# A decoder layer on eight cores: products on a set buffer at the start, and one half chunk of query weights split in two parts

**Trace summary.** One profiled execution on the slowest core, in us unless ns is written; L12 is line 12 of the kernel. 1 busy time (PEld: TensorE's weight loads), 2 busy tenths in 40 slices (PEclk: granted clock), 3 DMA queues, 4 the chain that ended last, 5 costly groups with the idle time before them and its releaser, 6 DMA issues.

```text
span 202.7 us, 4008 instructions; the slowest of 8 cores (200.8 to 202.7 us)
## 1 busy us (share of the span) xinstructions
PE 191.3 (94%) x1418; PEld 176.8 (87%) x1418; DVE 146.7 (72%) x275; ACT 132.0 (65%) x311; POOL 107.9 (53%) x103
## 2 busy tenths in 40 slices
PE   0699999998999999899999999989999999999994
PEld 0489888897898988788899999989999999999993
DVE  1421959997998765878778767767886986888761
ACT  2346787789969856689799645476764566655430
POOL 2264555944676296554842422657763766777200
DMA  5989995772400000530000089505699999910001
GB/s 86 334 267 359 317 305 131 212 239 110 124 36 0 0 3 0 201 124 3 0 0 3 2 285 273 223 13 186 190 225 413 316 236 318 186 41 26 0 5 52
DMA packets 11077, 29.61 MB, mean 146 GB/s; under 512 B 1264, under 2 KB 5424, under 8 KB 11056
## 3 DMA queue, kind: packets, MB, share of 16 engines
q1 hardware_dynamic: 10912, 29.21, 47.9%
q10 hardware_dynamic: 144, 0.13, 0.2%
HBM read 29.01 MB, written 0.33 MB: 145 GB/s over the span
## 4 chain that ended last, share of the span: by engine, by line
PE 92%; ACT 2%; DVE 2%; DMA 2%; issue 2%; ACTq 0%
PE bank L119 21%; PE bank L120 21%; PE bank L121 21%; PE bank L1093 7%; PE bank L1067 4%; PE bank L1177 3%; PE bank L1107 3%; PE bank L1005 3%; PE bank L1229 2%; DMA s_X<-x 2%; PE bank L1029 1%; ACT s_probs L575 1%; PE bank L961 1%; PE bank L970 1%; PE bank L1280 1%
## 5 line engine op out<-in xcount | busy, mean ns | idle before, releaser
L480 POOL TENSOR_TENSOR s_probs<-s_probs,s_rinv 128x512 f32<-128x512 f32 (+1 forms) x17 | 16.8, 990 | 19.5 <-DVE s_rinv L759 19.4
L486 POOL TENSOR_TENSOR s_item_rstd<-s_sums,s_neghalf 128x4 f32<-128x4 f32 x16 | 16.1, 1010 | 12.7 <-DVE s_sums L787 12.4
L638 ACT ACTIVATE s_silu<-bank 128x512 f32<-128x512 f32 x16 | 9.4, 596 | 18.0 <-PE bank L121 18.0
L119 PE MATMUL bank<-s_wdnH,s_innerL 128*128 128x256 f32 x64 | 18.2, 285 | 0.0
L120 PE MATMUL bank<-s_wdnL,s_innerH 128*128 128x256 f32 x64 | 18.1, 283 | 0.0
L121 PE MATMUL bank<-s_wdnH,s_innerH 128*128 128x256 f32 x64 | 18.1, 283 | 0.0
L853 DVE TENSOR_TENSOR bank<-s_act,s_shares 128x512 f32<-128x512 f32 x13 | 17.1, 1326 | 0.6 <-issue 0.4
L841 DVE TENSOR_TENSOR s_act<-bank,s_silu 128x512 f32<-128x512 f32 x16 | 11.0, 688 | 7.3 <-PE bank L121 7.2
L492 POOL TENSOR_TENSOR s_wgu3L<-s_raw,s_wgu3H 128x512 fp32r<-128x512 f32 x8 | 11.2, 1429 | 7.8 <-ACT s_wgu3H L609 7.8
L552 ACT ACTIVATE s_q<-bank 128x512 f32<-128x512 f32 x16 | 9.6, 599 | 7.4 <-PE bank L1005 2.9
L834 DVE TENSOR_TENSOR s_wdnL<-s_raw,s_wdnH 128x512 fp32r<-128x512 f32 x16 | 13.3, 829 | 1.1 <-ACT s_wdnH L616 1.1
(11 more groups left out here) (248 smaller groups left out, 746.8 us busy)
## 6 DMA issues: line engine op xcount, KB each, us to landing
s_raw<-experts SPq DMA_DIRECT2D x16, 768.0 KB, 13.1
s_stage<-attn SPq DMA_DIRECT2D x16, 512.0 KB, 7.1
s_stage<-fold SPq DMA_DIRECT2D x8, 384.0 KB, 3.5
s_shares<-weight_table SPq DMA_DIRECT2D x8, 384.0 KB, 10.8
s_stage<-attn SPq DMA_DIRECT2D x2, 256.0 KB, 6.2
s_stage<-ctx SPq DMA_DIRECT2D x1, 256.0 KB, 6.0
s_raw<-shared SPq DMA_DIRECT2D x1, 256.0 KB, 11.4
s_shares<-weight_table SPq DMA_DIRECT2D x2, 128.0 KB, 2.9
```

Source lines behind the costliest of these rows:

```text
L119: nc.tensor.matmul(out, ll, rh, start=start, stop=False, skip_group_check=True)
L480: nc.gpsimd.tensor_tensor(probs, probs, unit_slot("rinv", u)[:, heads_of(i)].unsqueeze(2).to_broadcast(list(probs.shape)), ALU.mult).then_ ...
L486: nc.gpsimd.tensor_tensor(item_slot("item_rstd", r), item_slot("sums", r), s["neghalf"][:], ALU.pow).then_inc(sem["item_rstd_ready"], 1)
```

**Timings so far.**

| what | before |
|---|---|
| time, median of 3 | 204.02 us |
| the profiled execution | 204.44 us, span 202.7 us on its slowest core |
| spans of the eight cores | 200.8 to 202.7 us |
| granted TensorE clock, mean of each core | 1.000 |
| TensorE busy | 191.3 us, 94% of the span |
| VectorE, ScalarE, GpSimd busy | 146.7, 132.0, 107.9 us |
| chain that ended last | TensorE 92%, ScalarE 2%, VectorE 2%, DMA 2%, issue 2% |

**Reference program.**

```python
x = x + attn(layernorm(x))            # 16 heads of 128, 4 key heads
x = x + xattn(layernorm(x), context)  # rmsnorm of q and k for each head
x = x + moe(layernorm(x))             # 64 experts, top 8, and one shared expert

# attn, first lines
q_flat = h @ Wq                       # (256 -> 2048)
k_flat, v_flat = h @ Wk, h @ Wv       # (256 -> 512)
gate, delta = q_flat @ Wg, v_flat @ Wd
bias = sigmoid(gate) * delta          # a key takes part only where bias > 0
```

**Change tried.** There are four parts.

- VectorE first sets 256 columns of the buffer `probs0` to 0.75. TensorE multiplies that buffer by itself, twelve times ahead of the first transposes and twice behind them; the results are overwritten unused.
- The second half of the first wq chunk is split, its high part by ScalarE and its low part by VectorE, and query 1 uses the parts like queries 2 to 7. Query 0 stays plain.
- The high parts of the cross query chunks 0 and 1 (`cwq`) stand later in ScalarE's list, and their low parts later in GpSimd's.
- On TensorE `scores(9)` and `turn_item(7)` change places, the first `ups` of the experts is cut in two around `turn_weights(1)`, and `gates(2)` stands behind `share(0)` and `table()`.

```diff
-SPLITS = [c for c in CHUNKS if c[0] not in ("wvT", "fold") and c != ("wq", 0)]
+SPLITS = [c for c in CHUNKS if c[0] not in ("wvT", "fold")]
-LOWS_DVE = [(("wq", 1), 0), (("wq", 2), 0), ...
+LOWS_DVE = [(("wq", 0), 1), (("wq", 1), 0), (("wq", 2), 0), ...
+        def second_query():
+            return stage(("wq", 0))[:, KT * TOK:].rearrange("p (k n) -> p k n", k=KT)
...
 # GpSimd
-                item_norm(1), normalise(3), low("cwq", 0), normalise(4), item_norm(2), low("cwq", 1), normalise(5), norm(2), normalise(6), item_norm(3), normalise(7), ...
+                item_norm(1), normalise(3), normalise(4), item_norm(2), low("cwq", 0), normalise(5), norm(2), normalise(6), item_norm(3), low("cwq", 1), normalise(7), ...
 # ScalarE, high(chunk)
+                    if chunk == ("wq", 0):
+                        nc.scalar.activation(half(split_target(chunk, 0), 1), second_query(), ACT.Copy).then_inc(sem["w_hi"], 1)
+                        return
...
-                whole_rows(), job("rows1", 0), high(("wq", 1)), job("q", 0), ...
+                whole_rows(), job("rows1", 0), high(("wq", 0)), high(("wq", 1)), job("q", 0), ...
-                ... exp(3), high(("cwq", 0)), o_hi(1), ... exp(4), high(("cwq", 1)), job("fold", 5), ... exp(6), squares(3), ...
+                ... exp(3), o_hi(1), ... exp(4), high(("cwq", 0)), job("fold", 5), ... exp(6), high(("cwq", 1)), squares(3), ...
 # VectorE
+                nc.vector.memset(s["probs"][0][:, 0:2, :], 0.75).then_inc(sem["warm_set"], 1)
-                stats(0), ... second_rows(), job("rows1", 0), low("wq", 1), ...
+                stats(0), ... second_rows(), job("rows1", 0), low("wq", 0), low("wq", 1), ...
 # TensorE
+                def warm_up(count):
+                    pe.wait_ge(sem["warm_set"], 1)
+                    for _ in range(count):
+                        nc.tensor.matmul(s_ps[0][:, 0:P], s["probs"][0][:, 0, :], s["probs"][0][:, 1, :], start=True, stop=True, skip_group_check=True)
-                first_rows(0), first_rows(1), whole_query(0), whole_query(1), query(2), ...
+                warm_up(12), first_rows(0), first_rows(1), warm_up(2), whole_query(0), query(1), query(2), ...
-                ... scores(9), turn_item(7)
+                ... turn_item(7), scores(9)
-                whole_half(0, True, 1), whole_half(1, False, 1), ups(1), turn_weights(1), gates(2), share(0), table(), ups(2)
+                whole_half(0, True, 1), whole_half(1, False, 1), ups(1, [0]), turn_weights(1), ups(1, [1]), share(0), table(), gates(2), ups(2)
```

More of the change, by code:

```diff
@@ L57 @@
 STAGED_BEFORE = [STAGE_OF[:c].count(STAGE_OF[c]) for c in range(len(CHUNKS))]
-LOWS_DVE = [(("wq", 1), 0), (("wq", 2), 0), (("wq", 3), 0), (("wk", 0), 0), (("wk", 0), 1), (("wv", 0), 0), (("wo", 0), 0), (("wo", 1), 0),
+LOWS_DVE = [(("wq", 0), 1), (("wq", 1), 0), (("wq", 2), 0), (("wq", 3), 0), (("wk", 0), 0), (("wk", 0), 1), (("wv", 0), 0), (("wo", 0), 0), (("wo", 1), 0),
             (("cwk", 0), 0), (("cwk", 0), 1), (("ctx", 0), 0), (("ctx", 0), 1)]
-LOWS_POOL = [(c, i) for c in SPLITS for i in range(2) if (c, i) not in LOWS_DVE]
+LOWS_POOL = [(c, i) for c in SPLITS for i in range(2) if (c, i) not in LOWS_DVE + [(("wq", 0), 0)]]
 LAST_LOW_DVE = {c: max([LOWS_DVE.index(x) + 1 for x in LOWS_DVE if x[0] == c], default=0) for c in SPLITS}
@@ L224 @@
 SEMAPHORES = """
-x_loaded x1_loaded first_half ident_ones ident_ready wgd_loaded cap_loaded gains_loaded consts_set gain_ready
+x_loaded x1_loaded first_half ident_ones ident_ready warm_set wgd_loaded cap_loaded gains_loaded consts_set gain_ready
 ln_stats ln_mv ln_var ln_rstd ln_xn
@@ L523, in _ @@
                 context_split(), low("wo", 2, [1]), low("wo", 3), key_gain(), normalise(0), low("cwk", 1), item_norm(0), normalise(1), normalise(2)
-                item_norm(1), normalise(3), low("cwq", 0), normalise(4), item_norm(2), low("cwq", 1), normalise(5), norm(2), normalise(6), item_norm(3), normalise(7), item_norm(4), item_norm(5), low("cwq", 2)
+                item_norm(1), normalise(3), normalise(4), item_norm(2), low("cwq", 0), normalise(5), norm(2), normalise(6), item_norm(3), low("cwq", 1), normalise(7), item_norm(4), item_norm(5), low("cwq", 2)
                 item_norm(6), low("cwq", 3), item_norm(7), norm(3), item_norm(8), normalise(8), item_norm(9), normalise(9), item_norm(10)
@@ L651, in _ @@
                 nc.scalar.preload_act_table(ACT.Exp)
-                whole_rows(), job("rows1", 0), high(("wq", 1)), job("q", 0), high(("wq", 2)), job("q", 1), job("q", 2), high(("wq", 3)), job("q", 3)
+                whole_rows(), job("rows1", 0), high(("wq", 0)), high(("wq", 1)), job("q", 0), high(("wq", 2)), job("q", 1), job("q", 2), high(("wq", 3)), job("q", 3)
                 job("q", 4), high(("wk", 0)), job("q", 5), high(("wv", 0)), high(("wo", 0)), job("q", 6), job("q", 7), high(("wo", 1))
@@ L657, in _ @@
                 job("v", 0), job("v", 1), exp(0), job("fold", 0), exp(1), squares(0), job("fold", 1), p_hi(0)
-                exp(2), job("fold", 2), o_hi(0), squares(1), p_hi(1), job("fold", 3), exp(3), high(("cwq", 0)), o_hi(1), turned(0), p_hi(2), squares(2), job("fold", 4)
-                exp(4), high(("cwq", 1)), job("fold", 5), o_hi(2), p_hi(3), job("fold", 6), exp(5), o_hi(3), p_hi(4), turned(1), exp(6), squares(3), turned(2), o_hi(4)
+                exp(2), job("fold", 2), o_hi(0), squares(1), p_hi(1), job("fold", 3), exp(3), o_hi(1), turned(0), p_hi(2), squares(2), job("fold", 4)
+                exp(4), high(("cwq", 0)), job("fold", 5), o_hi(2), p_hi(3), job("fold", 6), exp(5), o_hi(3), p_hi(4), turned(1), exp(6), high(("cwq", 1)), squares(3), turned(2), o_hi(4)
                 p_hi(5), job("fold", 7), exp(7), job("rows2", 0), p_hi(6), squares(4), o_hi(5), high(("cwq", 2)), squares(5), o_hi(6), turned(3)
@@ L711, in low @@
                             dve.wait_ge(sem["w_hi"], SPLIT[chunk] + 1)
-                            nc.vector.tensor_tensor(half(split_target(chunk, 1), i), half(stage(chunk), i), f32(half(split_target(chunk, 0), i)),
+                            source = second_query() if chunk == ("wq", 0) else half(stage(chunk), i)
+                            nc.vector.tensor_tensor(half(split_target(chunk, 1), i), source, f32(half(split_target(chunk, 0), i)),
                                                     ALU.subtract).then_inc(sem["w_lo_dve"], 1)
@@ L910, in key_biases @@
                     nc.vector.scalar_tensor_tensor(s["madd"][:], s["keep"][:], MASKED, s["bias0"][:], ALU.add, ALU.add).then_inc(sem["chain"], 1)
-                stats(0), moments(0), stats(1), moments(1), rows(0), rows(1), second_rows(), job("rows1", 0), low("wq", 1), low("wq", 2), low("wq", 3)
+                nc.vector.memset(s["probs"][0][:, 0:2, :], 0.75).then_inc(sem["warm_set"], 1)
+                stats(0), moments(0), stats(1), moments(1), rows(0), rows(1), second_rows(), job("rows1", 0), low("wq", 0), low("wq", 1), low("wq", 2), low("wq", 3)
                 gather_rows(), low("wk", 0), take_delta_parts(), low("wv", 0), take_delta(), low("wo", 0), take_parts(), low("wo", 1)
@@ L986, in wanted @@
                         job_taken(pe, ("rows1", 0))
-                        if i % 2 == 0:
+                        if i == 1:
+                            pe.wait_ge(sem["w_lo_dve"], 1)
+                        elif i % 2 == 0:
                             pe.wait_ge(sem["w_lo_dve"], LOWS_DVE.index((("wq", i // 2), 0)) + 1)
@@ L1193, in turn_weights, with project @@
                     nc.tensor.transpose(misc_ps[:, 256 + b * P:256 + (b + 1) * P], f32(s["comb"][:, b, :]), s["ident"][:]).then_inc(sem["comb_turned"], 1)
-                def project(d, bank, halves, at):
+                def project(d, bank, pair, at):
                     hi, lo = s["wgu"][d % GU_RING]
-                    for j in range(halves):
+                    for j in pair:
                         for kt in range(KT):
@@ L1205, in gates, with ups @@
                     pe.wait_ge(sem["silu_ready"], d - 1)
-                    project(d, gate_ps[d % 2], 2 if d < DUOS else 1, 0).then_inc(sem["gates_done"], 1)
-                def ups(d):
+                    project(d, gate_ps[d % 2], range(2 if d < DUOS else 1), 0).then_inc(sem["gates_done"], 1)
+                def ups(d, pair=range(2)):
                     pe.wait_ge(sem["gu_lo"], 2 * d - 1)
@@ L1214, in ups @@
                         pe.wait_ge(sem["act_ready"], d - 1)
-                    project(d, up_ps[d % 2], 2, HALF).then_inc(sem["ups_done"], 1)
+                    mm = project(d, up_ps[d % 2], pair, HALF)
+                    if 1 in pair:
+                        mm.then_inc(sem["ups_done"], 1)
                 def whole_half(d, up, b, pair=range(2)):
@@ L1284, in down @@
                     mm.then_inc(sem["down_done"], 1)
-                first_rows(0), first_rows(1), whole_query(0), whole_query(1), query(2), query(3), query(4), query(5)
+                def warm_up(count):
```

(6 more changed lines are left out.)

**After the run.** Faster: a run takes 0.51% less time than it did.

| | before | after |
|---|---|---|
| time, median of 7 | 204.05 us (203.99 to 204.97) | 203.17 us (202.68 to 203.37) |
| profiled execution: time, span on the slowest core | 204.44, 202.7 us | 203.37, 201.6 us |
| spans of cores 0 to 7, us | 201.4 202.3 201.4 202.7 201.3 201.0 201.1 200.8 | 200.6 199.6 200.3 199.7 201.6 199.7 201.0 200.1 |
| TensorE busy | 191.3 us (94%) | 193.2 us (96%) |

The ratio is 0.9949 (0.9936 to 0.9962): faster by 0.9 us. The forecast was 3.0 us. In the runs further down, executions in which some cores had a granted clock near 0.86 (217 us and more) are left out, and where a kernel had no others, its single cores with a clock above 0.99 are compared.

A forecast was written before the change was run, and what follows sets the result against it. TensorE was taken to bound the kernel where the change acts. From 204.0 us: 3.3 off for the earlier start, 0.5 added for late chunks, 0.2 off for the later cwq high part, giving 201.0 us, range 199.8 to 202.6.

The forecast's parts named there:

- the rate, and that useless products raise it: Start of the kernel: TensorE goes from 1.2 to 2.4 GHz before query 0, which takes 1.7 us instead of 3.4.
- the fear that the twelve useless products would hold up the transposes: Before query 0: at the slow rate they last 5.0 us, past 6.16; kernel 204.6 us; chance of slower 0.05.
- query 2 can follow at once: Behind query 1, ending at 11.5 us: the next chunk's low part is ready at 11.07 us, so query 2 need not wait.
- 6.72 us taken as what the plain products cost: Queries 0 and 1: their 16 plain instructions stand on the chain for 6.72 us, 0.42 us each.
- the split of query 1 counted as gain: Query 1: waits for its low part, starts at 10.1 us, takes 12 x 0.12 = 1.4 us, ends at 11.5 instead of 14.8.
- the later high part of the cross query chunks, counted as -0.2 us: Cross attention: moving the high part of cwq later takes 0.44 us off the chain, of which 0.2 us is counted.
- The new order ahead of the experts: TensorE's order ahead of the experts: claimed to change nothing, counted as nothing in the sum.
- 0.5 us for chunks that now come late further on: Behind query 2, TensorE busy from 20 to 30 us, DMA at 0.99 of its share: late chunks cost 0.5 us.

**Why the prediction was wrong.**

**The main cause.** The kernel is 0.9 us faster because the useless products, fourteen products of a set buffer around the first transposes, bring TensorE to its fast rate before the first real product: with them alone, and nothing else changed, a core's median span was 200.0 us against 201.8 us of the kernel before on the same chip (1.8 us less), and with the whole change 200.4 us. It is not the 3.0 us that were forecast for two reasons. The start gains 1.7 us instead of 3.3, for the most part since the next chunk of weights comes too late on the slowest core. And the moved copies of the cross query weights give 0.8 us back, of which a new order on TensorE recovers 0.3. That makes 1.2 us, and the slowest core's span fell by 1.1.

**Right: the rate, and that useless products raise it.** The forecast took the first plain products to run at 1.2 GHz, because a plain product of 256 columns took 0.84 us and a split pass of the same width 0.12 us, and expected them at 2.4 GHz after the change. Query 0 took 1.97 us with the tail of its last record, 1.6 us from first to last start, for 1.7 forecast, on all eight cores. The four transposes ahead of it gained too, which the forecast had not counted: from the first of them to query 0 it was 1.90 us before and 1.65 us on the slowest core after.

**In part true: the fear that the twelve useless products would hold up the transposes.** On the slowest core they ended at 5.73 us, 0.2 us before the first transpose could start. On the seven others the transposes could have started 0.25 to 1.26 us earlier than they did. On core 7 the rate rose only at 7.17 us, and query 0 started at 8.05 us, about 1.1 us late by an estimate. That this cost the kernel nothing in the profiled execution is luck: the slowest core was the one that was not held up.

**Wrong: "query 2 can follow at once", because the low part of the next chunk is ready "as before".** This step failed most. Query 2 is the first product that needs the second chunk of wq, and its low part, which VectorE subtracts once ScalarE has copied the high part. The forecast had it ready at 11.07 us, from the slowest core of before, on which the chunk had come early (ScalarE's copy started at 9.29 us). On core 4 of the same execution the copy started at 10.79 us, unseen then, since that core's TensorE was busy with plain products until 13.06 us. After the change the copy started at 10.98 us on core 4, now the slowest, and query 2 at 12.92 us instead of 11.5: 1.4 us of the 3.3 are lost there. On five of the eight cores query 2 did start at 10.9 to 11.6 us. Wherever the chunk was late, in three kernels, query 2 started 1.92 to 1.94 us behind that copy. In a run without the load of the second half of the first wq chunk (256 KB less ahead of the late chunk; query 1 then used the first half's weights) the latest start of the first product behind query 5 was 17.5 us instead of 18.8, and the kernel took 0.990 of the time before instead of 0.995.

**Wrong in part: 6.72 us taken as what the plain products cost.** That was one core, the one with the most slow products, and its last 0.4 us is the tail of the last record: query 2 started at 14.44 us there and not at 14.8. From first to last start the plain products took 4.7 to 6.3 us on the eight cores before, and 3.3 us when all are fast (with the useless products alone), so there were 1.4 to 3.0 us to win, 1.7 on the median core. That is near the 1.8 us that the useless products alone brought a core.

**Wrong: the split of query 1 counted as gain.** By the forecast's prices it saves 8 x 0.21 - 12 x 0.12 = 0.3 us at the fast rate, but query 1 has to wait for its own low part. From the start of query 0 to that of query 2, where the next chunk was early, it was 3.58 us with the split and 3.34 us with both queries plain and the useless products alone: beside the useless products the split costs 0.2 us. On a core with a late chunk query 2 waits anyway. Alone, in front of slow products, the split shortened a core's span by 0.7 us. That query 1 started at 10.20 us on core 4, for 10.1 forecast, is luck: it waited for the second half of the chunk to land, and on six other cores it started at 9.2 to 9.8 us.

**Wrong in sign: the later high part of the cross query chunks, counted as -0.2 us.** The forecast read 0.44 us of the high part of chunk 0 on the chain and saw it leave, but did not ask where that of chunk 1 goes. It goes ahead of the copy that empties TensorE's bank, and TensorE waits 0.69 and 0.41 us. With both chunks put back the time behind the first product after query 5 fell from 182.8 to 182.0 us. So +0.8 us instead of -0.2.

**Left out of the sum: `scores(9)` and `turn_item(7)` change places on TensorE.** With this order and the chunks put back, that stretch is 182.0 us against 182.3 before: -0.3 us. TensorE is busy 14.66 of 15 us between 75 and 90 us instead of 14.29, as a wait of 0.69 us becomes one of 0.31. The new order ahead of the experts was counted as nothing, and nothing is what it brought.

**Not seen on the slowest core: 0.5 us for chunks that now come late further on.** From the first product behind query 5 on, the kernel before took 182.2 to 182.5 us on every core, whether that product began at 18.3 or at 20.5 us. After the change it began at 16.8 to 18.8 us, and two cores waited 0.31 and 0.40 us for a later chunk, though not the slowest. With the 256 KB less three cores did, for up to 0.65 us. So late chunks further on do cost something, but the one that set the time was the second chunk, ahead of query 2.

**What to carry to other kernels.**

When an engine is made to start earlier, look on every core at when its next inputs land, not at when they were used: before the change a late chunk hid behind slow products, and the latest of eight cores sets the time. Each wait taken away uncovers the next: with the second chunk earlier, three cores waited for a later one. A copy taken off the chain lands somewhere else in the same engine's list; the place where it goes has to be read as carefully as the one that it leaves. Useless products on a buffer that is set at once are a cheap way to have the fast rate at the first real product, but their number has to be weighed: twelve were in the way of the transposes on seven of eight cores. And each part of a change is worth a run of its own: the useless products alone brought a core 1.8 us and all four parts together 1.4, while everything but the moved copies brought 2.45 us on another chip, where the useless products alone brought 2.0.

**What the runs showed of the hardware.**

- Equal work at the start of one execution took 4.7 to 6.3 us on the eight cores, with the same program and a granted clock of 1.00 in the records of all, since the rate changed between 1.2 and 2.4 GHz at different moments. The granted clock did not show it; the distance between starts did (0.21 and 0.12 us).
- The second wq chunk, asked for in the same way on every core, was taken up by ScalarE at 8.76 to 10.98 us, a spread of 2.2 us within one execution; on both of these cores ScalarE had been waiting for it (0.30 and 1.66 us).
- With the useless products alone some cores had a granted clock near 0.86 in all 12 executions, on the same two chips with the kernel before in 18 of 28, and on one of them with the whole change in 7 of 14. In one of the 12 the clock of core 0 read 0.89 from 12 to 16 us and 0.81 from 16 to 20 us. Whether the kernel has a part in that or chance alone is not settled. The Trainium skill (TensorE: Matmul & The Clock Gate, Part 1) tells of a third level, 13/16 of the clock, to which the whole die goes once the third of its four cores has started dense products. The 0.81 agrees with 13/16. "The whole die" does not: in another of the 12 cores 0, 1, 4 and 5 had 0.86 over the whole span and cores 2, 3, 6 and 7 had 1.00, so that half of each die was spared, and the measurement decides.
